# The 1/Z row of a softmax: VectorE's reciprocal replaced by Ln and Exp on ScalarE

### What is the reference?

```python
# layer 0: 16 heads of 64, causal
scores = jnp.einsum('bhqd,bhkd->bhqk', q, k) * scale
attn = jax.nn.softmax(scores + mask, axis=-1)
out = jnp.einsum('bhqk,bhkd->bhqd', attn, v)
...
# layer 1: one head of 1024, no mask
attn = jnp.einsum('bnd,bmd->bnm', q * scale, k)
attn = jax.nn.softmax(attn, axis=-1)
out = jnp.einsum('bnm,bmd->bnd', attn, v)
```

### What was edited?

Both reciprocals become two activations on ScalarE. Ln of Z times 2^55 is written over Z in PSUM, and Exp of minus that, with a bias of ln(2^55), writes 1/Z to where the reciprocal wrote it. The waits that stood on VectorE's count for this row now stand on ScalarE's. One memset at the start makes the bias.

```diff
+    P.do("vector", lambda e: e.memset(sc1[0:1, 14:15], float(np.log(2.0 ** 55))), inc="V")
...
-                        wbc = P.bank_waits("pE") + [("V", vrcs_[hh2])]
+                        wbc = P.bank_waits("pE") + [("S", vrcs_[hh2])]
...
-                            vrc = P.do("vector", lambda e, oz=oz, rr=rrows[hh2]: e.reciprocal(
-                                rr, oz[64:65, 0:512]),
-                                waits=[("T", oz_done[hh2]), ("V", P.cnt("V"))], inc="V")
-                            P.bank_consumed_add(["pC", "pD"][hh2], "V", vrc)
+                            vln = P.do("scalar", lambda e, oz=oz: e.activation(
+                                oz[64:65, 0:512], oz[64:65, 0:512], AF.Ln,
+                                scale=float(2.0 ** 55)),
+                                waits=[("T", oz_done[hh2]), ("S", P.cnt("S")),
+                                       ("V", vconstsV)], inc="S")
+                            vrc = P.do("scalar", lambda e, oz=oz, rr=rrows[hh2]: e.activation(
+                                rr, oz[64:65, 0:512], AF.Exp, scale=-1.0,
+                                bias=sc1[0:1, 14:15]),
+                                waits=[("S", vln)], inc="S")
+                            P.bank_consumed_add(["pC", "pD"][hh2], "S", vrc)
...
-                vrc = P.do("vector", lambda e: e.reciprocal(
-                    rrow1, pR[0:1, 0:256]),
-                    waits=[("T", P.cnt("T")), ("V", P.cnt("V"))], inc="V")
-                P.bank_consumed("pR", "V", vrc)
-                wbc = P.bank_waits("pT") + [("V", vrc)]
+                vln = P.do("scalar", lambda e: e.activation(
+                    pR[0:1, 0:256], pR[0:1, 0:256], AF.Ln,
+                    scale=float(2.0 ** 55)),
+                    waits=[("T", P.cnt("T")), ("S", P.cnt("S")), ("V", vconstsV)], inc="S")
+                vrc = P.do("scalar", lambda e: e.activation(
+                    rrow1, pR[0:1, 0:256], AF.Exp, scale=-1.0,
+                    bias=sc1[0:1, 14:15]),
+                    waits=[("S", vln)], inc="S")
+                P.bank_consumed("pR", "S", vrc)
+                wbc = P.bank_waits("pT") + [("S", vrc)]
```

### Where does the old version spend its time?

How to read it: one execution, slowest core, us unless ns; L and a number is a source line. 1 busy time by engine, 2 the same in 40 slices (tenths; PEclk the granted TensorE clock), 3 DMA queues, 4 the chain that set the end, 5 groups by cost and what they waited for, 6 DMA issues and landing times.

```text
span 8209.6 us, 71743 instructions; the slowest of 8 cores (8073.0 to 8209.6 us)
## 1 busy us (share of the span) xinstructions
PE 5112.3 (62%) x24266; PEld 2211.7 (27%) x24266; DVE 1863.0 (23%) x2597; ACT 2235.5 (27%) x2792; POOL 0.2 (0%) x4
## 2 busy tenths in 40 slices
PE   2226666566756665666859568312997398988910
PEld 1002112211311121112424234100342066666610
DVE  1333332323233223323111111133132000000011
ACT  2211554265245615550101001001200322222200
POOL 0000000000000000000000000000000000000000
PEclk9997778687867777778979789655789588999855
DMA  8410000000000000003433333321103000000033
GB/s 209 115 46 13 0 0 11 6 1 0 13 3 1 0 13 2 1 5 117 101 92 77 93 87 87 93 84 52 52 16 82 0 1 1 1 1 1 1 92 113
DMA packets 619785, 345.59 MB, mean 42 GB/s; under 512 B 495908, under 2 KB 549288, under 8 KB 619432
## 3 DMA queue, kind: packets, MB, share of 16 engines
q1 hardware_dynamic: 482728, 265.50, 12.6%
q10 hardware_dynamic: 136704, 75.52, 3.0%
HBM read 265.44 MB, written 75.50 MB: 42 GB/s over the span
## 4 chain that ended last, share of the span: by engine, by line
PE 47%; ACT 18%; DVE 14%; DMA 14%; issue 5%; SPq 1%; ACTq 1%; DVEq 0%
PE pS L121 22%; ACT big L601 13%; DVE big L632 5%; PE pD L121 4%; PE pC L121 4%; PE pS L1050 3%; DMA big<-g_s 3%; DMA big<-s_s 3%; PE pC L1050 2%; DMA stA<-x 2%; PE pC L625 2%; PE pS L549 2%; PE pD L1050 1%; PE pS L1038 1%; PE pS L583 1%
## 5 line engine op out<-in xcount | busy, mean ns | idle before, releaser
L601 ACT ACTIVATE big<-pS,negc 128x1024 bf16<-128x1024 f32 x1152 | 1283.9, 1114 | 311.7 <-DVE big L558 141.3
L121 PE MATMUL pS<-big,stA 128*128 128x512 bf16 x3968 | 965.5, 399 | 411.6 <-DMA stA<-wgT 263.8
L121 PE MATMUL pS<-big 128*128 128x256 bf16 (+1 forms) x6144 | 1050.5, 324 | 5.0 <-DVE big L740 3.8
L625 PE MATMUL pC<-big 128*65 128x512 bf16 x1152 | 509.3, 442 | 407.8 <-ACT big L601 249.5
L121 PEld LDWEIGHTS pS<-big 128*128 128x128 bf16 x6144 | 627.5, 102 | 345.9 <-issue 118.4
L121 PEld LDWEIGHTS pS<-big,stA 128*128 128x128 bf16 x3968 | 399.1, 102 | 949.3 <-issue 580.9
L583 PE MATMUL pS<-big 64*128 64x512 bf16 x2304 | 505.0, 445 | 57.7 <-DVE big L558 56.1
L610 DVE TENSOR_TENSOR big<-big 128x512 bf16<-128x512 bf16 x512 | 217.6, 425 | 1336.4 <-ACT big L601 1307.7
L625 PE MATMUL pD<-big 128*65 128x512 bf16 x1152 | 508.2, 441 | 0.0
L549 PE MATMUL pS<-big,ones_rf 1*64 1x512 f32 x256 | 241.6, 1044 | 370.7 <-DVE big L558 206.5
L1031 ACT ACTIVATE stA<-pS,negc 128x256 bf16<-128x256 f32 x512 | 242.9, 474 | 840.8 <-PE pS L121 829.0
(11 more groups left out here) (113 smaller groups left out, 4326.8 us busy)
## 6 DMA issues: line engine op xcount, KB each, us to landing
stA<-x SPq DMA_DIRECT2D x128, 256.0 KB, 2.9
big<-x SPq DMA_DIRECT2D x128, 256.0 KB
stA<-wgT SPq DMA_DIRECT2D x96, 256.0 KB, 2.8
stA<-wuT SPq DMA_DIRECT2D x96, 256.0 KB, 2.9
big<-wdT SPq DMA_DIRECT2D x32, 768.0 KB, 5.3
stA<-wqkvT SPq DMA_DIRECT2D x72, 256.0 KB, 2.9
x<-big ACTq DMA_DIRECT2D x64, 256.0 KB, 3.7
out<-big ACTq DMA_DIRECT2D x64, 256.0 KB, 3.8
```

Of the source, the lines that this page charges most:

```text
L121: lambda e, l=l, rr=rr, st=st, sp=sp, o=out_ap: e.matmul(o, l, rr, start=st, stop=sp),
L601: vex = P.do("scalar", lambda e, ppt=ppt, b=SPAIR[pr]: e.activation(ppt, b, AF.Exp, bias=negc[:, 0:1], scale=0.125), waits=wex, inc="S")
L625: sp=(kt == ktn - 1), oz=PSUM[ozn]: e.matmul(oz[0:65, 0:512], lv, pt, start=st, stop=sp), waits=wpv, inc="T")
```

### How long did it take before?

| | before |
|---|---|
| times of the runs | 8145.48 and 8360.67 us |
| the profiled execution | 8211.56 us |
| its span on the slowest core | 8209.6 us |
| TensorE, VectorE, ScalarE busy | 62%, 23%, 27% of the span |
| granted TensorE clock, eight cores | 0.789 to 0.803 |
| chain that ended last | PE 47%, ACT 18%, DVE 14%, DMA 14% |

### What did the forecast say?

ScalarE's exponentials limit layer 0's streaming blocks, and the two VectorE reciprocals lie on the path at block ends. Saving 229 us in layer 0 and 4 to 12 in layer 1, about 237 from 8145 to 8211, gives 7940 us, 7830 to 8080.

### What happened to the run time?

Change in run time: -3.6%.

| | before | after |
|---|---|---|
| median of all runs | 8175.36 us (10 runs) | 7842.15 us (11 runs) |
| lowest run | 8101.52 us | 7816.70 us |
| the profiled execution | 8211.56 us | 7819.68 us |
| its span on the slowest core | 8209.6 us | 7818.1 us |
| granted TensorE clock, eight cores | 0.789 to 0.803 | 0.811 to 0.814 |

The ratio of after to before is 0.9639, with a 95% interval of 0.9593 to 0.9685, so the kernel got 3.6% faster. In some executions of every kernel of this case the cores of one die or of both show a lower granted clock and the time is some per cent longer, so the ratios leave those out and are not those of the medians. The reciprocals of layer 0 made up 5% of the chain before; after, neither they nor Ln and Exp stand among the lines that the page lists for it.

The account below looks back on a forecast made before the run.

Parts of the forecast that it names:

- the length of the two reciprocals on the path at each block end: Layer 0's 64 block ends: two 3.35 us reciprocals on VectorE and the steps to the copy take 6.96 us a block.
- ScalarE's wait of 563 us ahead of its first copy: Layer 0's block ends: ScalarE's first copy waits for the second reciprocal, 563.2 us over 64 blocks, 8.8 us each.
- no table loads would come: Ln and Exp at the block ends sit in one table, so extra table loads are not in the sum.
- The prediction's strongest rival: Streaming Exp uses another table: four 1.283 us loads per layer 0 block, two per layer 1 block (328 + 41 us), near 8310 us.
- the 237 us forecast: Whole kernel: about 237 us saved, 229 us in layer 0 and 4 to 12 us in layer 1.
- two pairs with four hand-overs of 0.17 us take 3.38 us: Layer 0's block ends: two Ln/Exp pairs on ScalarE, 2 x 1.351 + 0.68 = 3.38 us, replace 6.96 us.
- 3.58 forecast: Layer 0's block ends: 6.96 - 3.38 = 3.58 us saved a block, 64 times = 229 us.
- 16 blocks give 4 to 12 us: Layer 1's attention: a 1.75 us reciprocal becomes a half-width pair under 1.35 + 0.17 us, saving 4 to 12 us.
- TensorE's clock, which the prediction left out of its sum: Shorter gaps may move TensorE's clock a little; no size was given.
- The base: Time of the kernel before from which the saving was subtracted: its lower times, 8145 to 8211 us.
- the 7940 forecast: Time of the changed kernel: 8145 to 8211 us minus 237 us, giving 7940 us.

### Why was the prediction right, and where its terms were off?

The main cause is the one that the prediction named, the length of the two reciprocals on the path at each block end. At the end of each of the 64 attention blocks of layer 0, two reciprocals on one partition, 3.35 us each, stood ahead of the first multiply and of ScalarE's next exponentials. Ln and Exp for both rows, on a ScalarE that was idle there, take 2.94 us up to the copy of the result, the reciprocals took 6.96. On one core, compared before and after, layer 0's attention fell from 2861.5 to 2611.2 us, 250 of the 287 us by which that core's span fell. In the runs the time went from 8175 to 7842 us (medians), with a ratio of 0.9639 (0.9593 to 0.9685). The median lies 12 us above the lower end of the stated range, 7830 to 8080 us, and three of the eleven runs lie below it: the mechanism was right, and the size was put too small.

The length was the cost and not the wait. The prediction read the reciprocals' place on the path from ScalarE's wait of 563 us ahead of its first copy. With the copy freed from the reciprocals, but the reciprocals kept, layer 0's attention fell by 39 us only, because the multiply stood behind them on VectorE all the same, and ScalarE's idle time moved to the next copy. With 321 us of unused reciprocals put on VectorE in the middle of the blocks, the changed kernel's stretch stayed at 2606.8 us. With Exp done twice at each block end it grew by 95.8 us, 1.52 a block. VectorE's time is free in the middle of a block, and each instruction on ScalarE's chain at its end is paid in full.

That no table loads would come held. The prediction read it from the layer norm's 16 pairs of Ln and Exp behind a single load. Layer 0's attention has two loads in each of its four head groups, in the kernel before and in the one after, around the square root ahead of the blocks, and none between Ln and Exp. The Trainium skill ("ScalarE: Activation LUTs", section "Table sets: the hidden batching unit") lists a set with both functions; the trace agrees, with these eight loads in 64 blocks. The prediction's strongest rival, four loads a block and a time near 8310 us, is closed by the same count.

The gain was larger than the 237 us forecast. These terms were off:

- The step "two pairs with four hand-overs of 0.17 us take 3.38 us" measured 2.94. Ln took 0.554 and Exp 0.682 us, 1.236 together where the layer norm's pair gave 1.351, which is 0.23 us a block. The four hand-overs (the idle time between an instruction and the one that waits for it) took 2.94 - 2 x 1.236 = 0.47 us together, 0.12 each and not the 0.17 of VectorE between its reciprocals, another 0.21. Some 0.05 us of the gain were not kept behind the copy: 3.97 us a block came out, against 3.58 forecast. Over the 64 blocks that is 25 us.
- The step "16 blocks give 4 to 12 us" for layer 1 bounded a pair of half width by the full one. Ln took 0.334 and Exp 0.464 us there, and TensorE waits 1.13 us ahead of its broadcast of 1/Z where it waited 2.00, 16 x 0.87 = 13.9 us. Layer 1's attention fell by 19 us, with the change made there alone as well (1217.0 against 1236.6 us). The 5 us left fit TensorE's clock, which the prediction left out of its sum: for the same 8722 matmuls TensorE was busy 1092.7 us there and 1103.4 before. No run separates them.
- The base was read too high. The time of 8177 us in the middle of 8145 and 8211 stands against 7842 / 0.9639 = 8136 us, which the ratio implies. That is 41 of the 98 us between the 7940 forecast and the 7842 measured.

About 273 us are accounted for in place: 250 + 4 + 19. Some 13 us more lie in stretches that the change does not touch; with the same code the largest of them differed by 12 us between two executions, so nothing shows that they are the change's. The times agree with the 273 where the clock was alike on all cores: the kernel before took 8084.67 to 8088.42 us in three runs at 0.799 to 0.804, and the changed kernel 7816.70 to 7826.71 in four at 0.810 to 0.815, some 267 us apart (an estimate, as they were not taken side by side). By this the 237 us forecast were short by some 30 to 36 us, less than the 57 that follow from 8136.

On the size of the new pair: The Trainium skill ("ScalarE: Activation LUTs", section "What ACT_TABLE_LOAD costs") gives, for tiles of 128 partitions, 186 ns and 0.833 ns an element for an activation, and some 93 ns more for a bias by pointer. By that page a pair of 512 elements is estimated at 0.61 + 0.71 = 1.32 us; the trace shows 1.24, and the measurement decides.

### What carries over to other kernels?

When an engine idles at the end of a block, add up what stands on the chain from there to the next block and move the longest link to an engine that is idle there, if the trace shows that its table stays loaded. Removing a wait alone gains little when the next consumer stands behind the same instruction in its engine's own order. For the price of the new instructions use the same shape with the same operands, and the new engine's own hand-over; here the pair was taken 9% too dear and the hand-over over 40%.

### What did the runs show of the hardware that was not expected?

The reciprocal's price goes up nearly in proportion to the row's elements: 1746 ns for 256 and 3352 for 512 on one partition, (3352 - 1746) / 256 = 6.27 ns an element. Ln on the same rows costs (554 - 334) / 256 = 0.86 ns an element. The Trainium skill ("VectorE: DVE Perf Modes", section "Walkthrough: the 8-slice pipeline in each mode") says that the reciprocal runs as an iterative divide. No run here shows the iterations.

A shorter gap ahead of TensorE's broadcast in layer 1 came with a better clock behind it. Windows of layer 1's attention on core 3 ahead of and behind one block end, of the kernel before, then of the kernel after; behind the busy times stands the granted clock:

```profile
7480.00:7492.00 12.00, 12.00 (x101) 9.09 (x100) 0.00 (x0) 2.37 (x5) 0.00 (x0) 1.00 0.00 0
7494.80:7506.00 11.20, 4.86 (x26) 3.02 (x25) 3.36 (x8) 3.56 (x9) 0.00 (x0) 0.54 0.01 2
```

```profile
7125.00:7137.00 12.00, 12.00 (x101) 9.10 (x100) 0.00 (x0) 2.37 (x5) 0.00 (x0) 1.00 0.01 1
7139.20:7150.30 11.10, 4.48 (x26) 2.90 (x25) 3.37 (x8) 3.55 (x9) 0.00 (x0) 0.69 0.01 1
```

Ahead of the block end, where TensorE is busy throughout, the clock is granted at its upper level of 2.4 GHz (1.00). In the stretch behind it the mean is 0.54 before and 0.69 after, so a part of it runs at the lower level of 1.2 GHz. At the two block ends ahead of this one the same stretch showed 0.61 and 0.51 before, and 0.65 and 0.56 after. The timeline of TensorE in these stretches shows what came ahead, again before and then after:

```profile
7494.28 0.67 PE L1061 MATMUL pS<-stA,ones_rf 1*128 1x256 f32 x2 [2.00 <-DVE stA L1056]
7494.88 1.33 PE L121 MATMUL pS<-big 128*128 128x256 bf16 x8
...
7504.53 1.63 PE L121 MATMUL pS<-big 128*128 128x256 bf16 x8
```

```profile
7138.65 0.67 PE L1073 MATMUL pS<-stA,ones_rf 1*128 1x256 f32 x2 [1.13 <-ACT stA L1067]
7139.25 1.05 PE L121 MATMUL pS<-big 128*128 128x256 bf16 x8
...
7148.90 1.49 PE L121 MATMUL pS<-big 128*128 128x256 bf16 x8
```

TensorE had waited 2.00 us ahead of its broadcast before and 1.13 after. The eight score matmuls right behind it take 1.05 instead of 1.33 us, and those at the restart 1.49 instead of 1.63. Only the second lies on the path, and its 0.14 us are not every block end's: at the two block ends ahead of this one the restart took 1.91 to 1.92 us in both kernels. The eight behind the broadcast took 1.05 and 1.83 us there before and 1.05 at both after.
